# Edge counts by destination instead of by window of five destinations, in a graph-network kernel, with its C messages regrouped

## The diff under test

A column group is now two destinations with 64 slots each (7 neighbouring destinations share a partition in the table of starts). `find_rows` works out for each destination in which step of 4 edges it starts and gathers no edges. `count_edges` gathers the edges itself, 64 for each of 128 x 2 destinations, four such pairs of blocks ahead. It subtracts no base: an edge of another destination gets a key out of the table's range (MISS), and the slots of the second destination get a key shifted by 98. Each one-hot pair is one matmul of 196 columns. A block is 256 destinations, so `convolve_counts` works in spans of 512, the last one of 256, and keeps its sums in an order with a stride of 7. In `product_edges` the C message is w * (g0 * e1) in place of (w * g0) * e1.

```diff
-WIN = 5
-WCOLS = WIN * HI        # 490
-BLK = 250
-BATCH = 4
-PAIRS = 3
+OWN = 7
+SLOT = 64
+PAIRS = NB // 2         # 49
+KEYS = 2 * HI           # 196
+BATCH = 16
+UNIT = 4
+UNITS_OF = P // UNIT    # 32
+URING = 3
+STAGED = 4
+MISS = 256
+BLK = 2 * P
 LAG = 2
...
# find_windows -> find_rows
-                for j in range(WG):
-                    if j >= 4:
-                        pool.wait_ge(taken, j - 3)
-                    for k in range(STAGED):
-                        pool.indirect_dma_start(out=staged[:, j, k]..., in_=edge_rows, ...)
...
-                for j in range(WG):
-                    split_group(j)
+                for k in range(OWN):
+                    last = dve.tensor_tensor(near_lt[:, :, k, :], near_f[:], own...to_broadcast([P, JG, FINE]),
+                        ALU.is_lt)          # JG = 14, FINE = 128
...
# count_edges, GpSimd
+                def gather(m):
+                    if m >= STAGED:
+                        pool.wait_ge(taken, m - (STAGED - 1))
+                    for h in range(2):
+                        pool.indirect_dma_start(
+                            out=staged[:, m % STAGED, h].rearrange("p e k -> p (e k)"), out_offset=None,
+                            in_=pairs_of_edges,
+                            in_offset=bass.IndirectOffsetOnAxis(ap=row_i[:, 2 * m + h:2 * m + h + 1], axis=0),
+                        ).then_inc(staged_landed[m % STAGED], 16)
...
# count_edges, VectorE
-                    dve.tensor_tensor(lo_hot[:, at:at + 2 * BATCH]..., lo_tab..., lo_pair..., ALU.is_equal)
-                    for n in range(i * BATCH, (i + 1) * BATCH):
-                        for v in range(2):
-                            last = dve.tensor_scalar(key_hot[:, n * 2 % RING + v], key_tab[:], key_t[:, v, n:n + 1],
-                                                     None, ALU.is_equal)
+                def split_pair(m):
+                    ...
+                    dve.tensor_scalar(hi_i[:, b], of[:, :, :, 0], 7, None, ALU.arith_shift_right)
+                    dve.tensor_scalar(lo_i[:, b], of[:, :, :, 0], P - 1, None, ALU.bitwise_and).then_inc(chain, 1)
+                    dve.tensor_tensor(hit[:, b], of[:, :, :, 1],
+                                      own[:, 2 * m:2 * m + 2, None].to_broadcast([P, 2, SLOT]), ALU.is_equal
+                                      ).then_inc(taken, 1)
+                    ...
+                    dve.tensor_copy(lo[:, b], lo_i[:, b]).then_inc(chain, 1)
+                    dve.scalar_tensor_tensor(key[:, b], hit[:, b], float(-MISS), hi_i[:, b], ALU.mult, ALU.add
+                                             ).then_inc(split, 1)
+                    dve.tensor_reduce(degree[:, 2 * m:2 * m + 2], hit[:, b], AX.X, ALU.add).then_inc(degree_ready, 1)
+
+                def make_hot(n):
+                    m, at = divmod(n * BATCH, P)
+                    here = slice(at, at + BATCH)
+                    if n >= 2:
+                        dve.wait_ge(unit_summed, (n - 1) * (BATCH // UNIT))
+                    for hot, tab, of, cols in ((lo_hot, lo_tab, lo_pair, P), (key_hot, key_tab, key_pair, KEYS)):
+                        halves = [P, BATCH, cols // 2, 2]
+                        last = dve.tensor_tensor(
+                            hot[:, n % 2].rearrange("p s (l k) -> p s l k", k=2),
+                            tab[:].rearrange("p (l k) -> p l k", k=2)[:, None].to_broadcast(halves),
+                            of[:, m % 3, here, None, :].to_broadcast(halves), ALU.is_equal)
+                    last.then_inc(hot_ready, 1)
...
# count_edges, TensorE
+                for u in range(ALL):
+                    ...
+                    for i in range(UNIT):
+                        n = u * UNIT + i
+                        mm = pe.matmul(sums[u % URING][:, i, 0:KEYS], lo_hot[:, n // BATCH % 2, n % BATCH],
+                                       key_hot[:, n // BATCH % 2, n % BATCH], start=True, stop=True)
+                    mm.then_inc(unit_summed, 1)
+                    if u >= LAG:
+                        sum_over(u - LAG)     # two matmuls of HI * UNIT = 392 columns
...
# count_edges, ScalarE, once for a unit of 4 matmuls
-                    act.activation(
-                        a_sb[:, b % 2, :, at * both:(at + 1) * both].rearrange("p h (w d) -> p h w d", w=2),
-                        sums[:, side:side + 2, 0:WCOLS].rearrange("p w (h d) -> p h w d", h=HI),
-                        ACT.Copy).then_inc(pair_kept, 1)
+                    act.activation(
+                        a_sb[:, m % 2].rearrange("p h (g d) -> p h g d", g=2)[:, :, :, at * UNIT:(at + 1) * UNIT],
+                        sums[u % URING][:, :, 0:KEYS].rearrange("p d (g h) -> p h g d", g=2), ACT.Copy
+                    ).then_inc(unit_kept, 1)
...
# convolve_counts: SPAN = 2 * BLK = 512 columns in place of 500
-                    act.activation(flat[:, s * SPAN:(s + 1) * SPAN], sums[s % 2][:], ACT.Copy,
-                                   scale=c.ok[:, 0:1]).then_inc(sums_kept, 1)
+                    g, past = 4 * s, 4 * s + 2 * blocks_of(s)
+                    while g < past:
+                        j, k = divmod(g, OWN)
+                        some = min(past - g, OWN - k)
+                        at = (g - 4 * s) * P
+                        mul = act.activation(by_own[:, j, k:k + some],
+                                             sums[s % 2][:, at:at + some * P].rearrange("p (k q) -> p k q", q=P),
+                                             ACT.Copy, scale=c.ok[:, 0:1])
+                        g += some
...
# product_edges
+                    dve.tensor_tensor(g0e[:], g0[:, :, None, :].to_broadcast(wide),
+                                      e1[:, :, :, None].to_broadcast(wide), ALU.mult).then_inc(chain_sem, 1)
+
                     dve.wait_ge(ad_ready, g + 1)
-                    dve.tensor_tensor(cg[:], w[:, :, 2 * MUL:3 * MUL], g0, ALU.mult).then_inc(chain_sem, 1)
...
                     dve.tensor_tensor(msg_bc[:, b, :, MUL:D].rearrange("p t (k u) -> p t k u", k=3),
-                                      cg[:, :, None, :].to_broadcast(wide),
-                                      e1[:, :, :, None].to_broadcast(wide), ALU.mult)
+                                      w[:, :, None, 2 * MUL:3 * MUL].to_broadcast(wide), g0e[:], ALU.mult)
```

More of the change, by code:

```diff
@@ L42 @@
 HI = NB
-WIN = 5
-WCOLS = WIN * HI
-NW = N // WIN
-WG = -(-NW // P)
-BLK = 250
[L48 to L55, removed]
-BATCH = 4
-RING = 2 * BATCH * 2
-PAIRS = 3
+OWN = 7
+JG = NB // OWN
+SLOT = 64
+STEP = 4
+COARSE = 32
+FINE = 128
+STEPS = -(-E // (STEP * COARSE)) * COARSE + 6 * COARSE
+MC = -(-STEPS // (COARSE * P))
+PAIRS = NB // 2
[3 more added lines that the diff above has]
+UNITS_OF = P // UNIT
+UBANKS = 2
+URING = 3
 LAG = 2
-HALF = HI // 2
+STAGED = 4
+MISS = 256
+BLK = 2 * P
+assert JG * OWN == NB and PAIRS * 2 == NB and E % STEP == 0 and P % BATCH == 0 and BATCH % UNIT == 0
 PART = 10
 SPAN = 2 * BLK
-NSPAN = N // SPAN
+NSPAN = -(-PAIRS // 2)
 HCH = 7
@@ L69 @@
 UNITS = (2, 2, 2, 1)
-MOST = 255
 LEADING = -4096
-assert NBLK % PART == 0 and PART % 2 == 0 and NHC * HCH == HI and HALF * 2 == HI and NW % BATCH == 0
+assert NHC * HCH == HI
 K_MSG = 1.679 / 8.0 / 4.0 / 8.0
@@ L544, in _ @@
                     pe.wait_ge(past_ready, i + 1)
-                    for j in range(WG):
+                    for j in range(JG):
                         mm = pe.matmul(quads[:, j:j + 1], past[:, i % 4, j * P:(j + 1) * P], one[:],
-                                       start=i == 0 and j == 0, stop=i == MC - 1 and j == WG - 1)
+                                       start=i == 0 and j == 0, stop=i == MC - 1 and j == JG - 1)
                     mm.then_inc(past_used, 1)
@@ L585, in sem @@
             return c.past_semaphores[-1]
-        key_i = sb("key_i", [P, HI, WIN], I32)
+        staged_landed = c.staged_landed
+        staged = sb("staged", [P, STAGED, 2, SLOT, 2], I32)
+        hi_i = sb("hi_i", [P, 2, 2, SLOT], I32)
+        lo_i = sb("lo_i", [P, 2, 2, SLOT], I32)
+        lo = sb("lo", [P, 2, 2, SLOT])
+        hit = sb("hit", [P, 2, 2, SLOT])
+        key = sb("key", [P, 2, 2, SLOT])
+        shift_i = sb("shift_i", [P, 1], I32)
+        upper = sb("upper", [P, 1])
+        shift = sb("shift", [P, 1])
@@ L593, in count_edges @@
+        key_hot = sb("key_hot", [P, 2, BATCH, KEYS], BF16)
         a_sb = sb("a_sb", [P, 2, HI, BLK], BF16)
[L594 to L598 removed]
@@ L599, in count_edges @@
-        pairs = BWIN // 2
-        both = 2 * WIN
+        degree = sb("degree", [P, NB])
+        total = sb("total", [P, 1])
+        ones = sb("ones", [P, P])
+        slow = sb("slow", [P, 1])
+        sums = [ctx.enter_context(nc.psum_tensor(f"a_sums{i}", [P, UNIT, 256], F32)) for i in range(URING)]
+        over_d = ctx.enter_context(nc.psum_tensor("a_over_d", [P, 512], F32))
+        turned = ctx.enter_context(nc.psum_tensor("a_turned", [P, 2, 2 * P], F32))
```

(137 more changed lines are left out.)

270 lines of the change are left out of this document (92 added, 178 removed).

## The program it belongs to

```python
# 12500 nodes of 128 values; 412500 edges, sorted by dst; each node is dst of 33 edges on average
def gcn_conv(x, src, dst, dout, din, W, b):
    m = (x * dout[:, None])[src]
    return segment_sum(m, dst) * din[:, None] @ W + b       # dout, din = degree ** -0.5
h = gcn_conv(gcn_conv(x, ..., W1, b1), ..., W2, b2)
x = layernorm(x + h)

# second layer; f0 (32) and f1 (32 x 3) are linear in x
weight = silu_scaled(edge_attr_64 @ W_fc1) @ W_fc2          # wA, wC, wD, wB of 32 each
g0, g1, e0, e1 = f0[src], f1[src], edge_attr_4[:, :1], edge_attr_4[:, 1:]
outA = wA * g0 * e0
outB = wB * einsum('euk,ek->eu', g1, e1) / sqrt(3)
outC = (wC * g0)[..., None] * e1[:, None, :]
outD = wD[..., None] * g1 * e0[..., None]
# each summed over dst, mixed with small weights, cos/sin of an angle, residual, layernorm
```

## Where the time went without the edit

| what | value |
|---|---|
| median of 3 runs | 8852.3 us |
| profiled execution: time / span | 8858.68 us / 8856.9 us |
| granted TensorE clock, mean | 0.883 of full speed |
| TensorE matmul busy | 7666.6 us (87%) |
| VectorE busy | 5237.0 us (59%) |
| ScalarE busy | 4088.0 us (46%) |
| GpSimd busy | 3591.5 us (41%) |

### One profiled run, no edit

How to read it: one execution, slowest core, us unless ns; L and a number is a source line. 1 busy time by engine, 2 the same in 40 slices (tenths; PEclk the granted TensorE clock), 3 DMA queues, 4 the chain that set the end, 5 groups by cost and what they waited for, 6 DMA issues and landing times. The chain is left out here.

```text
span 8856.9 us, 128455 instructions
## 1 busy us (share of the span) xinstructions
PE 7666.6 (87%) x37616; PEld 5771.0 (65%) x37617; DVE 5237.0 (59%) x12795; ACT 4088.0 (46%) x7196; POOL 3591.5 (41%) x3586
## 2 busy tenths in 40 slices
PE   1799999988999979999878888888888888888884
PEld 1333333336888858888767777777777777777774
DVE  4899999984333343333365555555555555555556
ACT  1577777765666646666542222222222222222224
POOL 6100002000000010000057777777777777777774
PEclk9999999998999989999987778777777877787876
DMA  1244443445555545555452322223232323322223
GB/s 31 62 100 93 93 100 73 105 93 166 143 143 143 143 134 142 142 143 143 128 147 78 79 78 78 79 78 79 78 79 78 79 78 79 79 78 79 78 75 99
DMA packets 630136, 880.48 MB, mean 99 GB/s; under 512 B 199533, under 2 KB 516940, under 8 KB 623456
## 3 DMA queue, kind: packets, MB, share of 16 engines
q1 hardware_dynamic: 500478, 495.87, 20.5%
q0 software_dynamic: 116640, 374.64, 17.7%
q10 hardware_dynamic: 12738, 6.40, 0.3%
HBM read 681.29 MB, written 195.26 MB: 99 GB/s over the span
## 5 line engine op out<-in xcount | busy, mean ns | idle before, releaser
L1451 POOL DMA_INDIRECT t_rows<-table,t_ends x3224 | 3182.7, 987 | 1009.3 <-issue 967.6
L893 ACT ACTIVATE c_wide_act<-c_raw 128x1000 fp32r<-128x1000 uint8 x1400 | 1454.1, 1041 | 693.0 <-PE c_sums L963 693.0
L945 DVE CAST c_wide_dve<-c_raw 128x1000 fp32r<-128x1000 uint8 x1400 | 769.0, 551 | 1381.0 <-PE c_sums L963 1380.9
L963 PE MATMUL c_sums<-c_wide_act,c_parts 128*128 128x500 f32 x5600 | 1504.6, 391 | 72.8 <-DVE c_parts L929 66.0
L1552 PEld LDWEIGHTS t_sums<-t_hot,t_msg_ad 128*128 128x128 f32 x6464 | 945.0, 230 | 935.7 <-issue 935.6
L1552 PE MATMUL t_sums<-t_hot,t_msg_ad 128*128 x6464 | 985.3, 318 | 639.6 <-DVE t_hot L1639 634.8
L633 DVE TENSOR_SCALAR a_key_hot<-a_key_tab,key_t 128x490 bf16<-128x490 f16 x5000 | 1469.5, 549 | 0.0
L677 ACT ACTIVATE a_a_sb<-a_sums 128x980 bf16<-128x980 f32 x1250 | 1246.1, 997 | 448.8 <-PE a_sums L660 426.9
L1605 DVE TENSOR_TENSOR t_ge<-t_rows,t_attrs 128x768 f32<-128x768 f32 x403 | 386.4, 959 | 1702.0 <-DMA t_rows<-table,t_ends 1558.0
L660 PE MATMUL a_sums<-a_key_hot,a_lo_hot 128*128 128x490 bf16 x5000 | 1310.9, 374 | 9.3 <-DVE a_key_hot L633 9.3
L1463 ACT ACTIVATE t_scal_t<-t_turned 128x512 f32<-128x512 f32 x403 | 240.7, 597 | 2303.2 <-PE t_turned L1511 2303.2
(11 more groups left out here) (201 smaller groups left out, 6118.4 us busy)
## 6 DMA issues: line engine op xcount, KB each, us to landing
c_raw<-a_dram SPq DMA_DIRECT2D x700, 437.5 KB, 3.5
a_dram<-a_a_sb POOLq DMA_DIRECT2D x50, 3062.5 KB, 17.8
t_scal<-in_edge_attr SPq DMA_DIRECT2D x403, 256.0 KB
t_rows<-table,t_ends POOLq DMA_INDIRECT x3224
t_ends<-in_edges SPq DMA_DIRECT2D x403, 8.0 KB
t_attrs<-in_edge_attr SPq DMA_DIRECT2D x403, 16.0 KB
table<-n_out SPq DMA_DIRECT2D x24, 256.0 KB, 2.3
n_xin<-in_x SPq DMA_DIRECT2D x24, 256.0 KB, 3.4
```

The costliest lines, as they stand in the source:

```text
L893: act.activation(to, of, ACT.Copy).then_inc(act_wide, 1)
L945: dve.tensor_copy(to, of).then_inc(dve_wide, 1)
L963: mm = pe.matmul(sums[s % 2][:], parts[:, part, h], wide[unit % 2][:, due % USLOTS, j], start=h == 0 and part == 0, stop=h == HI - 1 and p ...
L1451: pool.indirect_dma_start(out=rows[:, slot, t, :], out_offset=None, in_=table, in_offset=bass.IndirectOffsetOnAxis(ap=ends[:, slot, t:t + ...
```

## Forecast, written ahead of the run

Counting was to become bound by ScalarE, the convolutions by TensorE, the product stage by GpSimd's gathers. Sum: 8852 - 270 (counting) - 145 (start) + 30 (convolutions) = 8467, so about 8460 us, range 8370 to 8580.

## Measured

The edit saved 5.7% of the run time.

The changed kernel takes 8348.4 us (median of 4 runs, 8344.7 to 8350.8), the kernel before 8852.1 us on the same chip (4 runs). The ratio is 0.943, with a 95% interval from 0.9414 to 0.9447.

The account below looks back on a forecast made before the run.

Parts of the forecast that it names:

- Counting: Counting stage: ScalarE becomes the bound, 1390 us expected with imperfect overlap, 270 us less.
- the start: Ahead of counting: 208 us of edge gathers go, finer search and first pairs come in, about 145 us less.
- the convolutions: Both convolutions: TensorE-bound, 512 columns in place of 500, 15 us more each, 30 in all.
- the product stage: Product stage: GpSimd's gathers set the pace at 1.29 us each, so the regrouping changes nothing.
- ScalarE's 1568 copies of 784 elements: Counting: 798 to 850 ns each, scaled from 997 ns for 980 elements, about 1300 us together.
- VectorE's batch of 32 destinations: Counting: 5184 elements take 2.8 us at the old rate; 392 batches make 1095 us, splitting adds an estimated 70.
- the allowance for imperfect overlap: Counting: time added to ScalarE's copies (about 1300 us) and turning the pairs (40), giving 1390 us.
- The finer search and the first gathers: Ahead of counting: new work of perhaps 45 us for the search and 15 us for the first pairs.
- a matmul of 512 columns: Both convolutions: 230 ns a matmul in place of 225 ns with 500 columns.
- The last span of half width: Both convolutions: the half-empty last span was said to save little.
- 0.55 us more of VectorE's work: Product stage: the regrouping's extra work falls inside VectorE's idle 4.3 us a group and costs nothing.
- The feared way to a slower kernel: Counting: strided PSUM copy costs 1.3 us instead of 0.83, counting 2080 us, kernel about 9150 us; slower given 0.06.

## Review

### Why the prediction was wrong

The direction was right and the size was not: 392 us less were forecast, 504 us were measured, and the time of 8348 us lies 22 us below the range. Four terms were off. Counting gained 228 us more than forecast (498 against 270), the start 28 and the convolutions 59, and the product stage took back 188. That the time lies only 22 us below the range is luck: with the C messages formed as before, the changed kernel took 8171 us.

**The main cause of the gain is that counting needs a third less of both engines that bounded it.** It fell from 1684 to 1186 us. VectorE makes 5184 one-hot elements for 32 destinations where it made 4944 for 20 (162 against 247 for each), and TensorE streams 6272 x 196 + 3136 x 392 = 2.46 million columns in place of 7500 x 490 = 3.68 million. Both were needed: when VectorE's key comparisons were halved in the old kernel, counting fell by 84 us only, to 1600 us, with TensorE full. When VectorE and ScalarE were both relieved in the changed kernel (no new one-hots of the lower bits, copies of half the size), TensorE's own pace was 1071 us, and 1071 / 1600 is the ratio of the columns, 0.67.

**Counting, forecast at 1390 us, measured at 1186.** The step that failed was that ScalarE's 1568 copies of 784 elements take 798 to 850 ns each, scaled from copies of 980 that are 997 ns long. Those stood alone, with idle time ahead of each. The scaling held, as the shortest copy of 784 elements is 810 ns long; what failed was taking a copy's length for its cost. Back to back a copy takes 726 ns, as the changed kernel without its one-hots of the lower bits shows (ScalarE 600 of 600 us busy, counting 1154 us). That ScalarE becomes a bound was right, but it is not alone: VectorE's batch of 32 destinations takes 2.83 us, as forecast (2.8), which makes an estimated 1158 us with the splitting. The rest of the miss is the allowance for imperfect overlap, put at 50 us on top of 1340 and measured at 28 to 32 us over the two floors of 1154 and 1158. Another 22 us of the larger gain come from the starting point: counting before was taken as 1662 us, and by the measure used here it was 1684. In the Trainium skill, page "Perfetto Trace Analysis", section "Optimizing Scalar/DVE Operations", it says that an instruction's profiled latency is longer than the engine is busy, because the acknowledgement of the write overlaps with the next instruction; this trace agrees, with copies of 942 ns mean length every 727 ns. The gap is larger here than by the page, which puts ScalarE's access overhead on PSUM at about 51 ns of busy time and about twice that in the profiled length: lengths exceed the spacing by 84 ns for the shortest copy and by 215 ns on average.

**The start, forecast at 145 us less, measured at 173.** The gathers ahead of counting took 208 us, as the trace had it. The finer search and the first gathers, reckoned at 60 us, cost about 35, which is what is left of 208 less 173.

**The convolutions, forecast at 30 us more, measured at 29 us less.** The step was that a matmul of 512 columns takes 5 ns longer than one of 500. It takes 1.4 ns longer (226.6 against 225.2), so 4704 of them cost 6 us in each convolution. The last span of half width, said to save little, saves about 21 us in each (its 196 matmuls take 23 us where those of a full span take 44): the stages as a whole are 29 us shorter, 15 each.

**The product stage, forecast as unchanged, lost 188 us.** That GpSimd's gathers set its pace was right. The step that failed was that 0.55 us more of VectorE's work fall in VectorE's idle time and so cost nothing. A gather that starts while VectorE is in the middle of an instruction with two operands from SBUF is held until that instruction ends. The new product of two SBUF tiles takes 0.87 us where the old one, with an operand in PSUM, took 0.33, and so the product behind it, also of two SBUF tiles, came to lie on a gather's start in 389 of 403 groups, 0.49 us each, 190 us. With the old form of the C messages put back the stage fell to 4173 us and the kernel to 8171 us. With as many VectorE instructions of the same length, but one operand of the four leading products of each group taken from PSUM (which leaves factors out of the messages), it fell to 4063 us and the kernel to 8054 us. So it isn't the amount of VectorE's work. The Trainium skill, page "SBUF — State Buffer", section "SBUF: two separate sides", says that a VectorE instruction with two SBUF inputs and a GpSimd instruction that reads SBUF share a pair of ports as an exclusive lock, not a bandwidth split, and that the one that starts first has it for the whole instruction. By that rule the regrouping is no free work, and where VectorE starts first the runs agree: 0.49 us of hold beside two SBUF operands, 2 ns beside one in PSUM. Where the gather starts first they don't: in the kernel before, 389 C products of two SBUF tiles start 0.1 to 0.3 us into a gather, and take 948 ns beside gathers of 943 ns, so neither is held.

The feared way to a slower kernel, a ScalarE copy of 1.3 us because it reads PSUM with a stride of 256, didn't come: 726 ns.

### What to carry to other kernels

Where GpSimd issues gathers back to back and bounds a stage, an idle VectorE isn't free. Count VectorE's instructions that read two operands from SBUF, look in the timeline for gathers that are longer than the typical one and at what VectorE runs when they start, and give such an instruction a PSUM operand where there is one. A change in the order alone can move the hold to another instruction: when a reduction was moved ahead of the product of gathered rows and weights, that product held the gathers for 130 us in place of 190, but the first product of the group for 199 in place of 132, and the kernel took 8365 us in place of 8348.

Price a copy by the spacing of back-to-back ones, not by its length, and when two engines are both full, relieve both: halving VectorE's key comparisons alone bought 84 us here, relieving VectorE and TensorE some 500.

### What the runs showed that was not expected

- A gather that GpSimd issues has a median of 944 or 945 ns in all five product stages. It is lengthened only at its start: one that started beside a product of two SBUF operands, in the kernel with the reduction moved forward, took 1.65 us. Where the two start together the gather isn't held: in the kernel before, 399 gathers start within about 0.01 us of a 256-element product, which also reads two SBUF tiles, and are longer by 3 ns on average; that product then takes 462 ns in place of the 418 that it takes in the changed kernel.
- In the kernel whose four leading products of a group read one operand from PSUM, 937 gathers start beside the second or third of these products or the C product, all of 768 elements (383, 236 and 318), and are longer by 2 ns on average.
- In the new counting, where VectorE compares bf16 tiles of SBUF without a pause, the 98 gathers are 1561 ns long on average. They run four pairs ahead, so this costs counting nothing: VectorE waited 5.0 us for them in all.
- Matmuls of 500 and 512 columns in float32r have nearly the same spacing, 225.2 and 226.6 ns. What sets it, if not the columns, was not tried.
